# Experts of a routed feed-forward on one Trainium2 core: rows by indirect DMA instead of one-hot matmuls

## The chip, the cores and the metric

The kernel runs on one core of one Trainium2 chip. The metric is the device time of one execution in microseconds (us). The kernel before was timed three times: 1356.18, 1359.33 and 1361.95 us, median 1359.33. One execution was also profiled.

## What is computed

One layer of a Perceiver: cross-attention of 512 latents on 8192 context rows, self-attention, and a feed-forward with eight experts. Only the last part is touched by the change. Each of the 512 tokens goes to one expert of eight (of its two best, the one of the higher number), with the weight `wi` of that expert's softmax score:

```python
for i in range(n_exp):
    wi = wf[:, i:i + 1]
    h = jax.nn.relu(xf * wi @ w1[i] + b1[i])
    y = h @ w2[i] + b2[i]
    out = jnp.where(wi > 0, y, out)
...
x = x + _L0_ffn_ref(_layernorm(x, axis=-1), ...)
```

`xf` is 512 x 512, `w1[i]` 512 x 2048, `w2[i]` 2048 x 512, all float32.

## The kernel before

`feed_forward` (L1258) has two blocks; between blocks all engines wait for each other. The first, the **routing** (L1318 to L1453), normalises the rows, computes the gate on TensorE (L1342), and on VectorE (DVE), in some sixty small steps that wait for one another, finds each token's expert, its weight and its slot `pos`. The slots are sorted by expert and cut into tiles of 128 that hold one expert each; here there are eight tiles. The tile's expert stands in `table` (L1438). From then on SyncE (SP) issues the first eight weight loads (L1333).

The second block, the **experts**, is a loop over the tiles. The weights of an expert are eight chunks of 128 x 2048 floats (1 MB), four of w1 and four of w2, in eight buffers `raw[0..7]`. Products of full float32 precision are made of three passes at fp32r: each operand is split into a high part (a cast) and a low part (what the cast lost), and high x high, high x low and low x high are added in PSUM (`three`, L1567). A tile goes like this:

- ScalarE (ACT) casts chunk i to `wh` (`high`, L1722). DVE subtracts to get `wl` (`low`, L1647), but for the chunks in `POOL_LOW` = 1, 3, 7 GpSimd (POOL) does (L1524). `wh` and `wl` have four slots, so chunk 4+i takes the slot of chunk i once TensorE has used it.
- TensorE (PE) gathers the tile's rows with a one-hot matrix `perm` (L1555: eight matmuls, high and low rows), ACT copies them (L1727), PE transposes them (L1563), DVE splits them (L1659, L1661).
- PE makes four first products (12 matmuls each, w1 chunks 0 to 3; chunk 0's at the end of the tile before). ACT copies each out of PSUM (`hs`, L1746), PE transposes it (L1599), ACT adds b1 and applies ReLU in four pieces (L1738), DVE splits the result (`hT_h` L1681, `hT_l` L1683).
- PE makes four second products (w2 chunks 4 to 7) into bank 4. DVE adds b2 (L1702) and splits the sum (L1704, L1706); PE scatters it with the transposed one-hot matrix `permT` (L1639); DVE adds the four parts to the rows of `x` (L1709).

After the loop one DMA stores `x` (L1803). The order on each engine is written out by hand; every wait is on a semaphore. POOL's turn in the loop is `low` 7, the load of b1, `low` 1 and 3 of the next tile, the load of b2. SP loads a chunk again as soon as its `low` is done (L1503), so the loads run up to a tile ahead.

Of the kernel before, what the change touches and what calls it, by code (L numbers as in the profile page):

```python
# [12 lines left out]
P = 128  # L13
# [1244 lines left out]
def feed_forward(s, d, x, x_out):  # L1258
# [5 lines left out]
    with ExitStack() as ctx:  # L1264
# [6 lines left out]
        xn = sb("xn3", [P, NT, C])  # L1271
        xh, xl = sb("xs_h", [P, NT, C], F32R), sb("xs_l", [P, NT, C], F32R)
        pos = sb("pos", [P, NT])
        slot = sb("slot", [P, 1])
        table = sb("table", [1, TILES + 1], I32)
        iota = sb("iota", [P, P])
        w1 = [sb(f"w1_{i}", [P, NC, 512]) for i in range(HC)]
        w2 = [sb(f"w2_{i}", [P, 4, C]) for i in range(HC)]
        b1, b2 = sb("b1", [P, HID // P]), sb("b2", [P, C])
        loaded, table_done = sem("r_loaded"), sem("table_done")  # L1280
# [3 lines left out]
        w1_d = d["w1"].rearrange("e (k p) h -> e p k h", p=P)  # L1284
        w2_d = d["w2"].rearrange("e (j p) n -> e p j n", p=P)

        def chunk(e, i):

            if i < HC:
                return w1_d[bass.ds(e, 1), :, :, i * 512:i * 512 + 512].squeeze(0)  # L1290
            return w2_d[bass.ds(e, 1), :, 4 * (i - HC):4 * (i - HC) + 4, :].squeeze(0)


        with ExitStack() as rc:
            def rb(name, shape, dt=F32):
                return rc.enter_context(nc.sbuf_tensor(name, shape, dt))

            xnT = rb("xnT3", [P, NC, T])
            gw, gb = rb("gate_w", [P, NC, E]), rb("gate_b", [P, E])
# [10 lines left out]
            step, lg_made, shifted, exped, rank_made, oh_ready, scaled, xh_done = \  # L1310
                [rc.enter_context(nc.semaphore(n)) for n in ("r_step", "lg_made", "shifted", "exped", "rank_made",
                                                             "oh_ready", "xw_scaled", "xh_done")]
# [5 lines left out]
            with nc.Block() as block:  # L1318

                @block.sync  # L1320
                def _(sp):
# [3 lines left out]
                    sp.dma_start(iota[:, :], d["iota"].partition_broadcast(P)).then_inc(loaded, 16)  # L1325
                    sp.dma_start(slot[:, :], d["slots"]).then_inc(loaded, 16)
                    sp.dma_start(iota8[:, :], d["iota"][0:E].partition_broadcast(P)).then_inc(loaded, 16)
                    sp.dma_start(iotaT[:, :], d["iota"][0:TILES].partition_broadcast(P)).then_inc(loaded, 16)

                    sp.wait_ge(table_done, 1)  # L1330
# [5 lines left out]
                def _(pe):  # L1336
                    s.ln.tensor_turn(pe, 2, xn)
                    pe.wait_ge(loaded, 112)
                    s.ln.wait_kept(pe, 1)
                    for t in range(NT):  # L1340
                        for k in range(NC):
# [8 lines left out]
                              stop=True).then_inc(rank_made, 1)  # L1350

                @block.scalar
                def _(act):
# [4 lines left out]
                    for t in range(NT):  # L1358

                        act.wait_ge(scaled, t + 1)  # L1360
                        act.copy(xh[:, t, :], xn[:, t, :]).then_inc(xh_done, 1)

                @block.gpsimd
                def _(pool):
                    for t in range(2):
                        pool.wait_ge(xh_done, t + 1)
                        pool.tensor_tensor(xl[:, t, :], xn[:, t, :], xh[:, t, :].bitcast(F32), ALU.subtract)

                @block.vector
                def _(dve):  # L1370
# [68 lines left out]
                    for t in range(NT):  # L1439

                        dve.tensor_scalar(xn[:, t, :], xn[:, t, :], wt[:, t:t + 1], None, ALU.mult)\
                           .then_inc(scaled, 1)
# [8 lines left out]
                    for t in range(2, NT):  # L1451
                        dve.wait_ge(xh_done, t + 1)
                        dve.tensor_tensor(xl[:, t, :], xn[:, t, :], xh[:, t, :].bitcast(F32), ALU.subtract)  # L1453


        with ExitStack() as ec:
# [7 lines left out]
            POOL_LOW = (1, HC - 1, WC - 1)  # L1464
            perm = eb("perm", [P, NT, P], F32R)
            permT = eb("permT", [P, NT, P], F32R)
            posB = eb("pos_row", [P, T])
            xr = eb("xg_rows", [P, C])
            xg = [eb(f"xg_{i}", [P, NC, P], F32R) for i in "hl"]
            hs = [eb(f"hs{i}", [P, 512]) for i in range(2)]  # L1470
            hf = [eb(f"hf{i}", [P, 4, P]) for i in range(2)]
            hT = [eb(f"hT_{i}", [P, HID // P, P], F32R) for i in "hl"]
            y, yh, yl = eb("y", [P, C]), eb("yh", [P, C], F32R), eb("yl", [P, C], F32R)
            wh = [eb(f"wsplit_h{i}", [P, 4, 512], F32R) for i in range(WS)]
            wl = [eb(f"wsplit_l{i}", [P, 4, 512], F32R) for i in range(WS)]
            b1_in, b2_in = esem("b1_in"), esem("b2_in")
# [15 lines left out]
            with nc.Block() as block:  # L1492
# [54 lines left out]

                @block.tensor
                def _(pe):
                    def gather(it):  # L1550

                        pe.wait_ge(perm_done, it * NT + NT)
                        for t in range(NT):
# [285 lines left out]
```

## Time and profile before

| | |
|---|---|
| median of three runs | 1359.33 us |
| profiled execution: its time, its span | 1359.79 us, 1358.2 us |
| experts: from the first sum y to the last | 1104.5 to 1342.5 us |
| PE, DVE, ACT, POOL busy, share of the span | 88, 82, 63, 23% |

The span runs from the first to the last instruction; positions below are us from its start. A view of lines gives a group of equal instructions with their number, busy time and mean length. The view in order of time gives start and length. The chain of waits follows the work that ended last back from the end. A busy PE is not PE at its peak, since matmuls overlap.

### The profile page before, as it was taken

Reading aid. Unit: us, or ns where it says so; the run is one execution under the profiler, and the core shown is the slowest. Engines: PE = TensorE matmul, PEld = TensorE weight load, DVE = VectorE, ACT = ScalarE, POOL = GpSimd, SP = SyncE. Lnnn points to the kernel's source line nnn. Section 1 sums busy time; section 2 is a strip of 40 time slices with the busy share of each in tenths; the row PEclk is TensorE's granted clock in tenths of the full one; section 3 lists DMA queues with packets and bytes.
Section 4 is the critical chain, followed back from the end, with each engine's and each line's share of the span. In section 5 each row is a group of like instructions: output and inputs, shape, how many; then the busy total and the mean of one; then the engine's idle time right before and its main releaser. Section 6 shows DMA issues by size and latency. Waiting matters only on the chain. (4 is left out here: it accounts for less than half of the span.)

```text
span 1358.2 us, 17811 instructions
## 1 busy us (share of the span) xinstructions
PE 1190.2 (88%) x6018; PEld 740.3 (55%) x6018; DVE 1113.5 (82%) x1027; ACT 852.0 (63%) x1126; POOL 308.0 (23%) x153
## 2 busy tenths in 40 slices
PE   6699999999999999999999997586783588888885
PEld 4455555555555555555555542275543466666664
DVE  4498988988898898898898888946945689999997
ACT  3377776777677777777777775215721656666663
POOL 2010110010010010011011001425710444444444
PEclk9799999999999999999999999788875899999999
DMA  6834334433433434334433331438001967777671
GB/s 218 214 88 117 90 92 115 108 89 98 116 93 99 102 93 116 91 89 114 109 89 96 93 94 36 167 76 173 1 0 40 363 238 266 246 248 264 247 247 49
DMA packets 96198, 179.35 MB, mean 132 GB/s; under 512 B 12112, under 2 KB 12640, under 8 KB 96160
## 3 DMA queue, kind: packets, MB, share of 16 engines
q1 hardware_dynamic: 94192, 173.29, 44.1%
q0 software_dynamic: 1968, 5.58, 1.8%
q8 instruction: 21, 0.34, 0.1%
q14 instruction: 17, 0.14, 0.0%
HBM read 97.04 MB, written 2.10 MB: 73 GB/s over the span
## 5 line engine op out<-in xcount | busy, mean ns | idle before, releaser
L519 DVE TENSOR_TENSOR den_acc<-den_acc,probs 128x2048 f32<-128x2048 f32 x192 | 468.6, 2440 | 109.0 <-ACT probs L398 103.7
L398 ACT ACTIVATE probs<-psum 128x1024 f32<-128x1024 f32 x384 | 375.8, 1028 | 168.0 <-PE psum L300 166.6
L300 PE MATMUL psum<-wide,k_stack 128*128 128x512 f32 x1024 | 340.1, 415 | 28.8 <-ACT probs L398 18.0
L300 PEld LDWEIGHTS psum<-wide,k_stack 128*128 128x128 f32 x1024 | 172.5, 189 | 194.2 <-issue 105.6
L169 POOL TENSOR_TENSOR ctx_l<-ctx_raw,ctx_h 128x512 fp32r<-128x512 f32 x48 | 80.7, 1684 | 646.2 <-ACT ctx_h L402 646.2
L337 PE MATMUL psum<-probs,v 128*32 128x512 f32 x1536 | 191.1, 600 | 0.0
L1722 ACT CAST wsplit_h<-w 128x2048 fp32r<-128x2048 f32 x68 | 129.3, 1917 | 59.6 <-PE psum L1571 59.5
L1524 POOL TENSOR_TENSOR wsplit_l<-w,wsplit_h 128x2048 fp32r<-128x2048 f32 x26 | 133.0, 5118 | 142.0 <-ACT wsplit_h L1722 141.8
L519 DVE TENSOR_TENSOR den_acc<-den_acc,x 128x2048 f32<-128x2048 f32 x64 | 146.0, 2282 | 0.1
L398 ACT ACTIVATE x<-psum 128x1024 f32<-128x1024 f32 x128 | 131.2, 1028 | 7.1
L1647 DVE TENSOR_TENSOR wsplit_l<-w,wsplit_h 128x2048 fp32r<-128x2048 f32 x42 | 103.4, 2461 | 1.4 <-ACT wsplit_h L1722 1.3
L283 PE MATMUL psum<-wv_h,ctx_h 128*128 128x512 f32 x192 | 76.7, 400 | 12.0 <-DVE wv_l L479 12.0
L337 PEld LDWEIGHTS psum<-probs,v 128*32 128x32 f32 x1536 | 36.9, 108 | 84.3 <-issue 84.0
L1681 DVE CAST hT_h<-hf 128x512 fp32r<-128x512 f32 x32 | 79.7, 2491 | 0.0
L1571 PE MATMUL psum<-wsplit_h,hT_h 128*128 128x512 f32 x128 | 56.0, 438 | 27.0 <-DVE hT_l L1683 26.4
L286 PE MATMUL psum<-ctx_h,wk_h 128*128 128x512 f32 x192 | 76.6, 399 | 0.0
L283 PE MATMUL psum<-wv_l,ctx_h 128*128 128x512 f32 x192 | 76.4, 398 | 0.0
L283 PE MATMUL psum<-wv_h,ctx_l 128*128 128x512 f32 x192 | 76.0, 396 | 0.0
L286 PE MATMUL psum<-ctx_h,wk_l 128*128 128x512 f32 x192 | 75.8, 395 | 0.0
L286 PE MATMUL psum<-ctx_l,wk_h 128*128 128x512 f32 x192 | 75.6, 394 | 0.0
L337 PE MATMUL psum<-x,v 128*32 128x512 f32 x512 | 66.6, 592 | 0.0
L1571 PE MATMUL psum<-wsplit_h,xg_h 128*128 128x512 f32 x132 | 54.6, 413 | 8.8 <-DVE wsplit_l L1647 3.7
(215 smaller groups left out, 1726.6 us busy)
## 6 DMA issues: line engine op xcount, KB each, us to landing
w<-in_w SPq DMA_DIRECT2D x68, 1024.0 KB, 7.1
k_stack<-k_split SPq DMA_DIRECT2D x512, 128.0 KB, 2.7
ctx_raw<-in_ctxT SPq DMA_DIRECT2D x16, 768.0 KB, 4.7
b<-in_b POOLq DMA_DIRECT2D x9, 256.0 KB, 3.4
wide<-qh SPq DMA_DIRECT2D x8, 256.0 KB, 6.8
q_stack_s<-qh_s SPq DMA_DIRECT2D x8, 256.0 KB, 5.4
q_stack_s<-ql_s SPq DMA_DIRECT2D x8, 256.0 KB, 5.8
k_stack_s<-khl_s POOLq DMA_DIRECT2D x8, 256.0 KB, 10.9
```

The costliest lines, as they stand in the source:

```text
L169: pool.tensor_tensor(cl[par][:, k, :], craw[:, k, :], ch[par][:, k, :].bitcast(F32), ALU.subtract).then_inc(cl_done, 1)
L283: last = pe.matmul(bank(ps, 6), c[:, k, cols], w[:, k, :], start=(m == 0), stop=(m == 8))
L286: last = pe.matmul(bank(ps, 7), w[:, k, cols], c[:, k, :], start=(m == 0), stop=(m == 8))
L300: last = pe.matmul(sbank(j), ks[:, g, j, c * P:c * P + P], qs[:, j, g, :], start=True, stop=True)
L337: last = pe.matmul(ps[D * j:D * j + D, (4 + g % 2) * 512:(5 + g % 2) * 512], vb[par][:, c, hd:hd + D], pr[i % RING][:, j, :], start=(c == ...
L398: act.activation(pr[i % RING][:, 2 * pair:2 * pair + 2, :], ps[:, pair * 1024:pair * 1024 + 1024], ACT.Exp).then_inc((ea_done, eb_done)[pa ...
L519: dve.tensor_tensor(dacc[:, g, :, :], dacc[:, g, :, :], pr[i % RING][:, :, :], ALU.add).then_inc(den_added, 1)
L1524: pool.tensor_tensor(wl[i % WS][:, :, :], raw[i][:, :, :], wh[i % WS][:, :, :].bitcast(F32), ALU.subtract).then_inc(wl_pool, 1)
L1571: mm = pe.matmul(out, x[a][:, xcols, :], w[b], start=(first and m == 0), stop=(last and m == 2))
L1647: dve.tensor_tensor(wl[i % WS][:, :, :], raw[i][:, :, :], wh[i % WS][:, :, :].bitcast(F32), ALU.subtract).then_inc(wl_dve, 1)
L1681: dve.tensor_copy(hT[0][:, part, :], hf[i % 2][:, :, :]).then_inc(hh_kept, 1)
L1722: act.copy(wh[i % WS][:, :, :], raw[i][:, :, :]).then_inc(wh_done, 1)
```

## The change

Slots, experts and tiles stay as they were. What changes:

- **Routing.** One more small matmul turns the slots round: `read_at`, `write_at` and `slot_weight` hold for each slot its token's row (512 and up, which the scatter leaves out, for an empty slot of `write_at`) and weight. The rows of `x` and of the normalised `xn` are stored to HBM (`x_d`, `xn_d`), b1 and b2 are split by POOL and stored as two rows each. The multiplication by the weight and the split of the rows are gone.
- **Rows.** POOL gathers the tile's rows of `x_d` (to `res`) and the next tile's rows of `xn_d` (to `xr`) by indirect DMA; ACT applies the weight (`scale`). The sum of the second products and `res` goes to the output by an indirect scatter. `gather`, `perm`, `permT`, the scatter matmuls and the last store are gone.
- **Biases.** PE adds a bias as a thirteenth matmul of a product: `pick` has ones in two rows, `brow` holds the bias's high and low part in two rows, which POOL loads each tile.
- **ReLU.** ACT writes `hT_h` straight from PSUM, one instruction of 128 x 512 for each chunk in place of four; DVE makes `hT_l` from PSUM and `hT_h`.
- **Weights** lie in HBM chunk by chunk, 8 KB to a partition, in place of four pieces of 2 KB. `POOL_LOW` is 3 and 7; DVE takes `low` 1.

The diff, cut to its core:

```diff
-            if i < HC:
-                return w1_d[bass.ds(e, 1), :, :, i * 512:i * 512 + 512].squeeze(0)
-            return w2_d[bass.ds(e, 1), :, 4 * (i - HC):4 * (i - HC) + 4, :].squeeze(0)
+            return d["w12"][bass.ds(e, 1), i, :, :, :].squeeze(0)
...
+                    sp.dma_start(iota[:, :], d["iota_m"].partition_broadcast(P)).then_inc(loaded, 16)
+                    sp.dma_start(tok[:, :], d["token"]).then_inc(loaded, 16)
+                    sp.dma_start(marks[:, :], d["marks"].partition_broadcast(P)).then_inc(loaded, 16)
+                    sp.dma_start(x_d.rearrange("(t p) c -> p t c", p=P), x[:, :, :]).then_inc(rows_out, 16)
                     sp.dma_start(iota8[:, :], d["iota"][0:E].partition_broadcast(P)).then_inc(loaded, 16)
                     sp.dma_start(iotaT[:, :], d["iota"][0:TILES].partition_broadcast(P)).then_inc(loaded, 16)
 
+                    sp.wait_ge(s.ln.xn_done, 3 * NT)
+                    sp.dma_start(xn_d.rearrange("(t p) c -> p t c", p=P), xn[:, :, :]).then_inc(rows_out, 16)
...
+                    sp.wait_ge(rows_out, 32)
+                    sp.wait_ge(bias_out, 64)
                     sp.wait_ge(table_done, 1)
                     e = sp.value_load(table[0:1, 0:1], min_val=0, max_val=E - 1)
                     for i in range(WC):
...
+                    for t in range(NT):
+                        pe.wait_ge(put_done, t + 1)
+                        last = pe.matmul(ps[:, 1536:1536 + 2 * TILES], put[:, t, :],
+                                         what[:, t, :, :].rearrange("p a b -> p (a b)"),
+                                         start=(t == 0), stop=(t == NT - 1))
+                    last.then_inc(slots_made, 1)
...
-            POOL_LOW = (1, HC - 1, WC - 1)
...
+            POOL_LOW = (HC - 1, WC - 1)
...
+                    first = biases(slice(0, 1))
+                    pool.wait_ge(bias_out, 64)
+                    load_biases(*first)
+                    pool.memset(xs[:, :], 0.0).then_inc(scaled, 1)
+                    pool.wait_ge(slots_done, 3)
+                    pool.wait_ge(rows_out, 32)
+                    pool.wait_ge(scaled, 1)
+                    pool.tensor_copy(read_now[:, 0:1], read_at[:, 0:1]).then_inc(place_now, 1)
+                    pool.tensor_copy(weight_now[:, :], weight[:, 0:1]).then_inc(place_now, 1)
+                    pool.wait_ge(place_now, 2)
+                    pool.indirect_dma_start(xr[:, :], **at(xn_d, 0)).then_inc(rows_in, 16)
                     low(0, HC - 1)
                     with pool.Fori(0, tiles(pool)) as it:
+
+                        pool.tensor_copy(read_now[:, 1:2], read_at[:, bass.ds(it, 1)]).then_inc(place_now, 1)
+                        pool.tensor_copy(write_now[:, :], write_at[:, bass.ds(it, 1)]).then_inc(place_now, 1)
+
+                        pool.wait_ge(scaled, it + 2)
+                        pool.tensor_copy(read_now[:, 0:1], read_at[:, bass.ds(it + 1, 1)]).then_inc(place_now, 1)
+                        pool.tensor_copy(weight_now[:, :], weight[:, bass.ds(it + 1, 1)]).then_inc(place_now, 1)
+                        pool.wait_ge(place_now, it * 4 + 6)
+                        step()
+                        pool.indirect_dma_start(res[:, :], **at(x_d, 1)).then_inc(before_in, 16)
+                        pool.indirect_dma_start(xr[:, :], **at(xn_d, 0)).then_inc(rows_in, 16)
...
+                        following = biases(bass.ds(it + 1, 1))
+
+                        pool.wait_ge(w2_used, it * HC + HC + 1)
+                        pool.wait_ge(bias_out, 64)
+                        load_biases(*following)
+
+                        pool.wait_ge(y_done, it + 2)
+                        step()
+                        pool.indirect_dma_start(out, bass.IndirectOffsetOnAxis(ap=write_now[:, 0:1], axis=0), y[:, :],
+                                                None, bounds_check=T - 1, oob_is_err=False).then_inc(out_done, 16)
                         low(it + 1, HC - 1)
-                        pool.wait_ge(y_done, it + 1)
-                        pool.dma_start(b2[:, :], b2_src).then_inc(b2_in, 16)
+                        pool.wait_ge(out_done, it * 16 + 16)
 
...
+                        if i == 0:
+                            pe.wait_ge(b_in, it * 32 + 32)
+                        pe.matmul(bank(ps, i % 2), pick[:, :], brow[:, i * 512:i * 512 + 512], start=True, stop=False)
...
+                        pe.wait_ge(y_done, it + 1)
+                        pe.matmul(bank(ps, 4), pick[:, :], brow[:, HID:], start=True, stop=False)
...
-
-                        pe.wait_ge(pt_kept, it + 2)
-                        pe.wait_ge(yl_done, it + 1)
-                        for t in range(NT):
-                            for i, part in enumerate((yh, yl)):
-                                last = pe.matmul(bank(ps, sc_bank[t]), permT[:, t, :], part[:, :],
-                                                 start=(i == 0), stop=(i == 1))
-                            last.then_inc(sc_made, 1)
...
+                    dve.memset(y[:, 0:1], 0.0).then_inc(y_done, 1)
                     low(0, 0)
...
-                    dve.tensor_copy(posB[:, :], bank(ps, 4)).then_inc(pt_kept, 1)
                     keep(0)
+                    low(0, 1)
                     low(0, 2)
...
-                            dve.wait_ge(hf_kept, it * HC + i + 1)
-                            dve.tensor_copy(hT[0][:, part, :], hf[i % 2][:, :, :]).then_inc(hh_kept, 1)
+                            turned = bank(ps, 2 + i % 2).rearrange("p (k n) -> p k n", n=P)
                             dve.wait_ge(hh_kept, it * HC + i + 1)
-                            dve.tensor_tensor(hT[1][:, part, :], hf[i % 2][:, :, :], hT[0][:, part, :].bitcast(F32),
-                                              ALU.subtract).then_inc(hl_kept, 1)
...
-                        dve.tensor_scalar(permT[:, :, :].rearrange("p t n -> p (t n)"), posB[:, :], slot[:, 0:1], None,
-                                          ALU.is_equal).then_inc(pt_kept, 1)
-                        dve.tensor_scalar(slot[:, :], slot[:, :], float(P), None, ALU.add).then_inc(pos_down, 1)
-                        dve.tensor_scalar(pos[:, :], pos[:, :], -float(P), None, ALU.add).then_inc(pos_down, 1)
-                        dve.wait_ge(pos_down, it * 2 + 2)
-                        place(it + 1)
+                            dve.scalar_tensor_tensor(hT[1][:, part, :], turned, 0.0, hT[0][:, part, :].bitcast(F32),
+                                                     ALU.max, ALU.subtract).then_inc(hl_kept, 1)
+
...
                         low(it + 1, 0)
-
+                        low(it + 1, 1)
                         keep(it + 1)
...
+                        dve.wait_ge(before_in, it * 16 + 16)
+                        dve.wait_ge(place_now, it * 4 + 3)
+                        dve.tensor_tensor(y[:, :], bank(ps, 4), res[:, :], ALU.add).then_inc(y_done, 1)
                         low(it + 1, 2)
...
+                    def scale(it):
+
+                        act.wait_ge(rows_in, it * 16 + 16)
+                        act.activation(xs[:, :], xr[:, :], ACT.Copy, scale=weight_now[:, 0:1]).then_inc(scaled, 1)
...
-                                last = act.activation(hf[i % 2][:, q, :],
-                                                      ps[:, (2 + i % 2) * 512 + q * P:(2 + i % 2) * 512 + q * P + P],
-                                                      ACT.Relu, bias=b1[:, j:j + 1])
-                            last.then_inc(hf_kept, 1)
-
-                        act.wait_ge(b1_in, it * 16 + 16)
+                            act.activation(hT[0][:, 4 * i:4 * i + 4, :].rearrange("p q n -> p (q n)"),
+                                           bank(ps, 2 + i % 2), ACT.Relu).then_inc(hh_kept, 1)
+
...
+                                relu(i - 1)
+                            if i == 1:
+
+                                act.wait_ge(xg_made, it + 1)
+                                scale(it + 1)
+                        relu(HC - 1)
...
+        "w12": np.ascontiguousarray(np.concatenate(
+            [f("L0_ffn_w1").reshape(8, 4, P, 4, 512).transpose(0, 3, 2, 1, 4),
+             f("L0_ffn_w2").reshape(8, 4, 4, P, 512).transpose(0, 1, 3, 2, 4)], axis=1)),
```

How the order moves. On POOL, in the loop; rows name the engine's instructions with the line, ISA and REGISTER_ALU rows being waits and counters. Before, one turn from the low part of chunk 7 (done just above) to the end:

```order
L1528 ISA
L1528 TENSOR_LOAD table
L1528 ISA x2
L1541 ISA
L1542 ISA [waits hf_kept]
L1542 DMA b1<-in_b1c 128x16
L1523 ISA
L1524 TENSOR_TENSOR wsplit_l1<-w1_1,wsplit_h1 128x2048 [waits wh_done]
L1523 REGISTER_ALU
L1524 TENSOR_TENSOR wsplit_l3<-w1_3,wsplit_h3 128x2048 [waits wh_done]
L1546 ISA [waits y_done]
L1546 DMA b2<-in_b2 128x512
```

With the change the turn begins with four copies of one column, a sum of one column and two gathers, ahead of the low part of chunk 7 (which follows):

```order
L1595 COPY read_now<-read_at 128x1
L1596 REGISTER_ALU
L1596 COPY write_now<-write_at 128x1
L1598 REGISTER_ALU
L1599 ISA [waits scaled]
L1599 COPY read_now<-read_at 128x1
L1600 REGISTER_ALU
L1600 COPY weight_now<-slot_weight 128x1
L1601 REGISTER_ALU
L1579 TENSOR_TENSOR spare<-eps 128x1 [waits place_now]
L1603 DMA rows_before<-x2_d,read_now 128x512
L1604 DMA rows<-xn_d,read_now 128x512
```

and it ends, after that low part, with the biases, the scatter and the low part of chunk 3:

```order
L1574 DMA bias_rows<-b1_d 2x2048
L1575 ISA
L1575 DMA bias_rows<-b2_d 2x512
L1579 TENSOR_TENSOR spare<-eps 128x1 [waits y_done]
L1614 DMA out<-y,write_now 512x512
L1561 ISA
L1562 TENSOR_TENSOR wsplit_l3<-w1_3,wsplit_h3 128x2048 [waits wh_done]
L1617 ISA
L1593 REGISTER_ALU [waits out_done]
```

The low part of chunk 1 has gone to DVE; three indirect DMAs, four copies and two sums of one column have come to POOL, and its turn now waits for the scatter to land (`out_done`).

On ACT, in the first half of a tile's turn: the casts of chunks 4 to 6. Before:

```order
L1722 CAST wsplit_h0<-w2_0 128x2048 [waits h_made,w_in4]
L1745 REGISTER_ALU
L1746 COPY hs1<-psum 128x512 [waits h_made]
L1722 CAST wsplit_h1<-w2_1 128x2048 [waits h_made,w_in5]
L1738 ACTIVATE hf0<-psum,b1 128x128 [waits ht_made]
L1738 ACTIVATE hf0<-psum,b1 128x128 x3
L1745 REGISTER_ALU
L1746 COPY hs0<-psum 128x512 [waits h_made]
L1722 CAST wsplit_h2<-w2_2 128x2048 [waits h_made,w_in6]
```

Now:

```order
L1757 COPY hs1<-psum 128x512 [waits h_made]
L1737 CAST wsplit_h1<-w2_1 128x2048 [waits h_made,w_in5]
L1752 ACTIVATE hT_h<-psum 128x512 [waits ht_made]
L1763 REGISTER_ALU
L1741 ISA [waits xg_made]
L1742 ACTIVATE rows_weighted<-rows,weight_now 128x512 [waits rows_in]
L1756 REGISTER_ALU
L1757 COPY hs0<-psum 128x512 [waits h_made]
L1737 CAST wsplit_h2<-w2_2 128x2048 [waits h_made,w_in6]
```

Between the ReLU of chunk 0 and the copy of product 2 stands the weighting of the next tile's rows, which waits for their gather (`rows_in`); before, the rows' copy stood among the four casts at the end of the turn.

## Rows read from the trace of the kernel before

**Rows 1.** The page: span, and busy time of each engine.

```profile
span 1358.2 us, 17811 instructions
...
PE 1190.2 (88%) x6018; PEld 740.3 (55%) x6018; DVE 1113.5 (82%) x1027; ACT 852.0 (63%) x1126; POOL 308.0 (23%) x153
```

**Rows 2.** Busy time by stretch: us, then PE, PEld, DVE, ACT, POOL, PEclk, DMA share, GB/s.

```profile
1050.00:1074.00 24.00, 9.03 (x30) 6.45 (x31) 12.74 (x19) 10.12 (x8) 7.79 (x5) 0.67 1.04 388
1105.20:1139.10 33.90, 29.48 (x134) 22.85 (x133) 32.39 (x31) 22.48 (x30) 16.28 (x5) 1.00 0.67 230
```

**Rows 3.** Lines of DVE from 1060 to 1352 us: xcount, busy, mean ns, idle before.

```profile
L1647 DVE TENSOR_TENSOR wsplit_l<-w,wsplit_h 128x2048 fp32r<-128x2048 f32 x42 | 103.4, 2461 | 1.4 <-ACT wsplit_h L1722 1.3
L1681 DVE CAST hT_h<-hf 128x512 fp32r<-128x512 f32 x32 | 79.7, 2491 | 0.0
```

**Rows 4.** Chain of waits from 1106 us: start, length, what.

```profile
1116.79 0.35 DVE hT_h L1681
...
1121.03 2.28 DVE wsplit_l L1647
1123.32 4.79 DVE hT_h L1681
```

**Rows 5.** DVE in order of time from 1208 us: start, length.

```profile
1212.38 3.16 DVE L1647 TENSOR_TENSOR wsplit_l<-w,wsplit_h 128x2048 fp32r<-128x2048 f32 x1
...
1225.64 4.86 DVE L1681 CAST hT_h<-hf 128x512 fp32r<-128x512 f32 x1
...
1240.13 0.68 DVE L1702 TENSOR_TENSOR y<-psum,b 128x512 f32<-128x512 f32 x1
```

**Rows 6.** POOL in order of time from 1205 us.

```profile
1208.78 4.62 POOL L1524 TENSOR_TENSOR wsplit_l<-w,wsplit_h 128x2048 fp32r<-128x2048 f32 x1 [7.75 <-ACT wsplit_h L1722]
...
1224.49 5.73 POOL L1524 TENSOR_TENSOR wsplit_l<-w,wsplit_h 128x2048 fp32r<-128x2048 f32 x1 [10.59 <-ACT wsplit_h L1722]
1230.15 0.56 POOL L1542 DMA_DIRECT2D b<-in_b1c  x1
```

**Rows 7.** POOL and DVE in the routing, in order of time.

```profile
1048.17 2.80 POOL L1367 TENSOR_TENSOR xs_l<-xn,xs_h 128x512 fp32r<-128x512 f32 x2 [53.54 <-ACT xs_h L1361]
...
1048.75 1.04 DVE L1447 SCALAR_TENSOR_TENSOR route<-cum,route 128x32 f32<-128x32 f32 x1
```

**Rows 8.** POOL at the start of the span, in order of time.

```profile
0.89 0.10 POOL L238 MEMSET eps<- 128x1 f32 x1 [0.29 <-POOLq L1832]
```

**Rows 9.** Lines of ACT from 1060 to 1352 us.

```profile
L1722 ACT CAST wsplit_h<-w 128x2048 fp32r<-128x2048 f32 x68 | 129.3, 1917 | 59.6 <-PE psum L1571 59.5
...
L1746 ACT COPY hs<-psum 128x512 f32<-128x512 f32 x32 | 19.0, 595 | 30.9 <-PE psum L1571 30.8
```

**Rows 10.** Tiles b1 and b2: ns min/median/max of an issue, and from issue to landing.

```profile
L1546 POOL DMA_DIRECT2D b<-in_b x8: 566/566/566, 1110.9 to 1348.8; - x8
...
DMA to landing us min/median/max: 1.8/3.4/5.8
```

**Rows 11.** Tile y: its eight sums, first and last start.

```profile
L1702 DVE TENSOR_TENSOR y<-psum,b x8: 680/692/694, 1104.5 to 1342.5; 128x512 f32<-128x512 f32 x8
```

**Rows 12.** From 1021 us in order of time: routing, start of the experts.

```profile
1028.48 7.00 PE L1342 MATMUL psum<-gate_w,xnT 128*128 128x8 f32 x32 [1.37 <-DMA iotaT<-in_iota]
...
1047.81 12.60 SPq L1333 DMA_DIRECT2D w<-in_w  x8
...
1060.99 0.48 DVE L1665 MEMSET pos_row<- 128x512 f32 x1 [8.22 <-PEq L1318]
...
1062.11 0.63 POOL L1533 DMA_DIRECT2D b<-in_b1c  x1 [11.14 <-issue]
...
1068.90 0.50 PE L1571 MATMUL psum<-wsplit_h,xg_h 128*128 128x512 f32 x1 [1.70 <-DVE xg_l L1661]
```

**Rows 13.** The last DVE instruction, in order of time.

```profile
1348.63 2.35 DVE L1647 TENSOR_TENSOR wsplit_l<-w,wsplit_h 128x2048 fp32r<-128x2048 f32 x1
```

**Rows 14.** The last issue of SP, in order of time.

```profile
1353.50 0.39 SPq L1803 DMA_DIRECT2D out<-x  x1
```

More of the change, by code:

```diff
@@ L1463, in feed_forward @@
             WS = HC
[L1464 to L1468 removed]
+            POOL_LOW = (HC - 1, WC - 1)
+            xr, xs = eb("rows", [P, C]), eb("rows_weighted", [P, C])
+            res, y = eb("rows_before", [P, C]), eb("y", [P, C])
+            read_now, write_now = eb("read_now", [P, 2], I32), eb("write_now", [P, 1], I32)
@@ L1546, in _ @@
-                        pool.dma_start(b2[:, :], b2_src).then_inc(b2_in, 16)
+                        pool.wait_ge(out_done, it * 16 + 16)
                 @block.tensor
                 def _(pe):
-                    def gather(it):
-                        pe.wait_ge(perm_done, it * NT + NT)
-                        for t in range(NT):
-                            for i, part in enumerate((xh, xl)):
-                                last = pe.matmul(bank(ps, 5), perm[:, t, :], part[:, t, :],
-                                                 start=(t == 0 and i == 0), stop=(t == NT - 1 and i == 1))
-                        last.then_inc(xr_made, 1)
@@ L1569, in three @@
                         w = (wh[i % WS][:, q, :], wl[i % WS][:, q, :])
                         for m, (a, b) in enumerate(((0, 0), (0, 1), (1, 0))):
-                            mm = pe.matmul(out, x[a][:, xcols, :], w[b], start=(first and m == 0),
-                                           stop=(last and m == 2))
+                            mm = pe.matmul(out, x[a][:, xcols, :], w[b], start=False, stop=(last and m == 2))
                         return mm
@@ L1648, in low @@
                                           ALU.subtract).then_inc(wl_dve, 1)
-                    def place(it):
-                        for t in range(NT):
-                            dve.tensor_scalar(perm[:, t, :], iota[:, :], pos[:, t:t + 1], None, ALU.is_equal)\
-                               .then_inc(perm_done, 1)
                     def keep(it):
@@ L1796, in layer @@
         attention.close()
-        feed_forward(s, d, x1, x1)
-        done = ctx.enter_context(nc.semaphore("out_done"))
-        with nc.Block() as block:
-            @block.sync
-            def _(sp):
-                sp.dma_start(out.rearrange("(t p) c -> p t c", p=P), x1[:, :, :]).then_inc(done, 16)
-                sp.wait_ge(done, 16)
+        feed_forward(s, d, x1, out)
 def kernel(**inputs):
```

195 lines of the change are left out of this document (93 added, 102 removed).

## The prediction

> **What bounds the kernel now.** I read the page first: no engine is full over the span, PE has 88% and DVE 82% [rows 1]. Such means mix stages, so the second view is the busy time by stretch. While the first weights come in, DMA has a share of 1.04 at 388 GB/s; in a tile's turn it has 0.67 at 230 GB/s, so the loop does not wait for HBM, and DVE is the fullest engine, 32.4 of 33.9 us [rows 2]. The turn of a tile is what the eight sums `y` are apart: 1104.5 to 1342.5 us over seven turns, 34.0 us each [rows 11].
>
> What fills DVE? By line, 42 low parts of 2461 ns and 32 casts `hT_h` of 2491 ns, for a quarter of the elements [rows 3]. The reader should stop there. The chain of waits shows the same cast at 0.35 us and at 4.79 us, two of each kind in a tile [rows 4]. Side by side with POOL the reason appears: the cast that starts at 1225.64 and takes 4.86 us ends with the low part that POOL began at 1224.49 and ended at 1230.22; that one took 5.73 instead of 4.62 because it had first waited for the DVE low part that ended at 1225.72; and the DVE low part of 1212.38, 3.16 us in place of 2.28, waited until POOL's ended at 1213.40 [rows 4, 5, 6]. So DVE and POOL take turns: an instruction of DVE with two inputs from SBUF, or a cast from SBUF to SBUF, and one of POOL exclude each other for their whole length, and who waited goes next. Size does not protect: a DVE step on 32 elements took 1.04 us while POOL ran [rows 7]. The sums `y`, with one input in PSUM, always take 0.68 to 0.69 [rows 5, 11].
>
> **The loop, part by part.** The ReLU from PSUM removes the four `hT_h` casts, 79.7 us in all or 10 us a tile [rows 3]. `permT`, `perm`, the splits of `y` and the four additions to `x` go too. DVE gains one low part, 2.28 us. POOL loses one of three. So DVE needs six low parts (13.7), four `hT_l`, `xg_h`, `xg_l` and `y` at 0.7 like `y` before [rows 11] (4.9): 18.6 us. The time in which the two exclude each other is 13.7 + 2 x 4.6 = 22.9 us a tile. PE loses 16 of some 134 matmuls a tile and gets 5: 29.5 x 123/134 = 27.1 us [rows 2]. The 8.4 MB of weights and 0.8 MB of rows would take 23.7 us at 388 GB/s. All of this is below 34, and by it the gain would be 7 us a tile.
>
> What is late next is a ring through POOL. Its turn begins with small copies of indices and two gathers, and these come only after its low part 3 of the turn before, which comes after the scatter, which waits for `y`. ACT stands still in the middle of its turn for the gather's rows (the weighting), and behind the weighting are queued the copy of product 2, the cast of chunk 6, ReLU 1, the copy of product 3 and the cast of chunk 7; PE waits for those copies, POOL's low part 7 for the last cast. Around the ring, with durations from the rows:
>
> - POOL's low part 7: 4.6 [rows 6].
> - DVE's low parts 0 and 1 have queued behind it: 2 x 2.3; then `xg_h`, `xg_l`, `y` at 0.7: 6.7.
> - POOL's sum of one column, which stands ahead of the scatter, reads SBUF; DVE goes from `y` straight to low part 2, so it waits 2.3.
> - Issue of the scatter, c. Low part 3: 4.6.
> - DVE's low part 4 has waited for that and goes first: 2.3. Then five instructions of one column, 0.1 each like POOL's smallest [rows 8]: 0.5.
> - Two gathers issued, 2c. The second lands: 3.4 from issue as the median of the biases, less their issue of 0.57 [rows 10]: 2.8.
> - ACT: weighting, copy, cast, ReLU, copy, cast: 4 x 0.6 + 2 x 1.9 = 6.2 [rows 9].
> - After ReLU 1 DVE has `hT_l` and low part 6 to do, 3.0, while ACT needs 2.5 to the end of cast 7; low part 7 waits the other 0.5.
>
> The sum is 30.5 + 3c. No row shows the issue of an indirect DMA. From below it is a direct one, 0.57; a gain beyond that is excluded, since the same 128 rows are written down and indices are read on top. From above I bound it by what a DVE low part can add, 0.57 + 2.3 = 2.9. I take 0.9, near the direct one, as the nearest row. The ring is then **33.2 us**, against 34.0: seven turns give 5.6 us. So the 10 us of casts are nearly given back, to POOL's waits and to ACT's.
>
> The Trainium skill (DMA: Bandwidth & Descriptors, Anatomy of one DMA) gives a DMA issued from GpSimd a fixed 2.0 us plus its bytes over 436 GB/s, an estimate of 2.6 us for 256 KB. The trace has 3.4 in the median. By the page each turn would be 0.8 us shorter and the forecast 5.6 us lower.
>
> The rest of the loop hangs on this ring, and I cost it at nothing: PE's bias matmuls (PE has 6 us of slack, and if the ring opened they would cost 1.1 us a tile); the bias loads, issued after low part 7 and landed some 5 us later, when PE comes from the last second product and DVE from `xg_l` 6.0 us after low part 7; and the weights' new order, since a chunk's load has most of a turn. ReLU in one instruction saves ACT time four times; the one on the ring is counted.
>
> **Before and after the loop.** SP issues four more transfers ahead of the one that the gate's matmuls already wait 1.37 us for, one of them 1 MB of `x`: between 4 x 0.4 [rows 14] and that plus 2.7 for 1 MB at 388 GB/s; I take 3 us, and it moves the table and the loads. The routing block ended with SP's eighth load issue, 1047.81 + 12.60 = 1060.4 [rows 12], held by a full queue. With a quarter of the pieces I take it that this hold goes; then DVE's slot work ends the block, which loses six instructions on the rows and gains some fifteen small steps and a matmul: about 1056. From there to the first product: 1.1 to POOL's first issue as before [rows 12], two bias issues 1.2, a memset and copies 0.9, gather 0.9, landing 5.2 (the longest, 5.8, since the queues are full of weights, less its issue) [rows 10], weighting, cast, low part and row split 0.6 + 1.9 + 2.3 + 1.4. That is 1071.5, against 1068.9 [rows 12]: **+2.6 us**. If SP is still held the block opens at 1063.4 and it is +10.
>
> At the end the last `y` starts at 1342.5 and the span ends at 1358.2, 15.7 later, since four additions, a low part, the store's issue at 1353.5 and its landing follow [rows 1, 11, 13, 14]. With the change: `y` 0.7, wait 2.3, step and scatter 1.0, low part 3 4.6, under which the scatter lands, and 1.0 to leave (between 0.3 and the 2.5 from DVE's last instruction to SP's issue [rows 13, 14]): 9.6. That is **-6.1 us**.
>
> Sum: 2.6 - 5.6 - 6.1 = -9.1 on the profiled execution's 1359.8 us, which is 0.5 above the median of the runs: **1351 us**.
>
> **Rivals.** First, **the small instructions of POOL do not wait** for DVE. For it: no row shows a POOL instruction of one column beside DVE; against it, POOL's low part waited and a DVE step of 32 elements did [rows 6, 7]. The ring then loses 2.3 at the copies, and at the scatter 1.0 (low part 3 waits for low part 2 instead): 29.9 a turn, -23 us, 1328.
>
> The Trainium skill (SBUF — State Buffer, Who interferes with whom) speaks of GpSimd instructions that read SBUF, of whatever size, and says that who comes second fully blocks. The trace agrees for the sizes it has (3.16 for 2.28 us); by the page this rival falls.
>
> Second, the other side: **the gathers wait too**. POOL reads the indices from SBUF when it makes a gather. At that moment DVE has just done `hT_l` 0 and starts low part 5. If the reading is excluded like a copy, the ring is 2.2 longer, 35.4 a turn, +15 us: 1367. An issue of 1.6 instead of 0.9 does the same without any wait (3 x 0.7), both together give about 1382. For it: three issues and a landing lie on the ring, and each has no row; against it, POOL's direct DMAs begin at once beside DVE (0.56 to 0.57 each time) [rows 6, 10]. It decides from 1.3 us a turn on (9.1/7): there the kernel is no faster than before.
>
> Third, **the ring is open**: gathers so early that ACT never waits, PE bounds with 27.1: -43 us, 1308. Against it: the order within POOL's turn. And the weights' new order may change no transfer at all: then the hold of SP stays, 7 us, and the result is about 1358, within the forecast's reach.
>
> **How the numbers follow.** The forecast's case has 0.48; alone it reaches from 1342 (c at 0.57) to 1361 (c at 1.3, or SP held). The small instructions not waiting 0.20, the gathers waiting or dear 0.27, the open ring 0.05. A measurement can tell 0.5% from no change, 6.8 us: 1352.5 and 1366.1. Faster: 0.23 of the forecast's case, 0.20, 0.05: 0.48. The same: 0.22 and 0.05 of the second rival: 0.27. Slower: 0.03 and 0.22: 0.25. The range, 1324 to 1378, leaves out the open ring, the ends of both other rivals and little else.
>
> **What would show it.** Right: `hT_l` always 0.7; ACT's idle time ahead of the weighting, ended by a gather's landing, some 4 us a tile; POOL's sum of one column starting when DVE's low part 2 ends, its first copy when low part 4 ends; sums `y` 33 us apart; the issue of a gather near 0.9. Wrong: ACT never idle for rows; sums `y` under 31 or over 35 us apart; gathers of over 1.3 us; a first product later than 1076 us.

## The result, and the profile after

The changed kernel takes 1386.09 us (median of 4 runs, 1381.39 to 1390.17) against 1357.87 before: 1.020 times, 95% interval 1.016 to 1.0245. It is slower by 28 us; the forecast said faster by 9, and its range ended at 1378.

```profile
span 1379.5 us, 17522 instructions
## 1 busy us (share of the span) xinstructions
PE 1170.1 (85%) x5929; PEld 731.6 (53%) x5929; DVE 1032.1 (75%) x899; ACT 833.4 (60%) x1026; POOL 337.4 (24%) x225
```

DVE has lost 81 us of busy time [rows 1], the 10 us a tile that the forecast gave the casts, and no engine is full. Busy time of one turn (us, then PE, PEld, DVE, ACT, POOL, PEclk, DMA share, GB/s), and the sums `y`:

```profile
1105.90:1142.90 37.00, 27.92 (x120) 22.34 (x119) 20.85 (x13) 19.67 (x17) 20.61 (x13) 0.86 0.64 234
```

```profile
L1725 DVE TENSOR_TENSOR y<-psum,rows_before x8: 680/686/693, 1106.5 to 1367.0; 128x512 f32<-128x512 f32 x8
```

DVE had 32.4 of 33.9 us [rows 2] and has 20.9 of 37.0. The sums are 260.5 / 7 = 37.2 us apart, not 34.0 [rows 11] and not the forecast 33.2.

For the head, the two executions are laid side by side from the first load of the routing, since attention ahead of it took 6.5 us less in the execution profiled after. Before, and then after, in order of time:

```profile
1021.55 0.37 SPq L1322 DMA_DIRECT2D gate_w<-in_gate_w  x1
```

```profile
1015.05 0.37 SPq L1329 DMA_DIRECT2D gate_w<-in_gate_w  x1
...
1025.01 7.00 PE L1362 MATMUL psum<-gate_w,xnT 128*128 128x8 f32 x32 [4.16 <-DMA iotaT<-in_iota]
...
1044.43 4.18 SPq L1353 DMA_DIRECT2D w<-in_w  x8
...
1050.42 0.63 POOL L1574 DMA_DIRECT2D bias_rows<-b_d  x1 [30.27 <-issue]
...
1053.10 1.07 POOL L1591 DMA_INDIRECT rows<-xn_d,read_now  x1 [0.51 <-POOL weight_now L1589]
...
1061.52 0.72 ACT L1742 ACTIVATE rows_weighted<-rows,weight_now 128x512 f32<-128x512 f32 x1 [12.23 <-DMA rows<-xn_d,read_now]
...
1068.33 0.63 PE L1633 MATMUL psum<-wsplit_h,xg_h 128*128 128x512 f32 x1
```

From that load to the first product it was 47.35 us and is 53.28 (+5.9); from there to the first `y` 35.6 and 38.2 (+2.6); seven turns take 260.5 for 238.0 (+22.5); from the last `y` to the end 12.5 for 15.7 (-3.2). Together +27.8, near the 28.2 between the medians.

The ring, in one turn. POOL, then DVE, then ACT, in order of time (a row with x2 groups two instructions):

```profile
1107.25 2.17 POOL L1579 TENSOR_TENSOR spare<-eps 128x1 f32<-128x1 f32 x1 [5.68 <-DVE y L1725]
1109.58 1.07 POOL L1614 DMA_INDIRECT out<-y,write_now  x1 [0.16 <-issue]
1110.66 4.65 POOL L1562 TENSOR_TENSOR wsplit_l<-w,wsplit_h 128x2048 fp32r<-128x2048 f32 x1
1115.23 2.28 POOL L1595 COPY read_now<-read_at 128x1 int32 x1
...
1118.29 2.89 POOL L1603 DMA_INDIRECT rows_before<-x_d,read_now  x1
1121.49 0.95 POOL L1604 DMA_INDIRECT rows<-xn_d,read_now  x1 [0.30 <-issue]
1133.09 5.06 POOL L1562 TENSOR_TENSOR wsplit_l<-w,wsplit_h 128x2048 fp32r<-128x2048 f32 x1 [10.65 <-ACT wsplit_h L1737]
1138.10 0.57 POOL L1574 DMA_DIRECT2D bias_rows<-b_d  x1
...
1144.85 2.17 POOL L1579 TENSOR_TENSOR spare<-eps 128x1 f32<-128x1 f32 x1 [5.64 <-DVE y L1725]
```

```profile
1107.08 2.28 DVE L1691 TENSOR_TENSOR wsplit_l<-w,wsplit_h 128x2048 fp32r<-128x2048 f32 x1
1112.02 5.45 DVE L1691 TENSOR_TENSOR wsplit_l<-w,wsplit_h 128x2048 fp32r<-128x2048 f32 x1 [2.65 <-ACT wsplit_h L1737]
...
1117.99 2.30 DVE L1691 TENSOR_TENSOR wsplit_l<-w,wsplit_h 128x2048 fp32r<-128x2048 f32 x1
1130.77 0.69 DVE L1712 SCALAR_TENSOR_TENSOR hT_l<-psum,hT_h 128x512 fp32r<-128x512 f32 x1 [10.48 <-ACT hT_h L1752]
...
1137.67 4.83 DVE L1691 TENSOR_TENSOR wsplit_l<-w,wsplit_h 128x2048 fp32r<-128x2048 f32 x2 [1.10 <-ACT wsplit_h L1737]
```

```profile
1127.24 0.72 ACT L1742 ACTIVATE rows_weighted<-rows,weight_now 128x512 f32<-128x512 f32 x1 [11.76 <-DMA rows<-xn_d,read_now]
```

POOL's sum of one column takes 2.17 us, the rest of DVE's low part 2; its first copy 2.28, all of low part 4, which itself had waited (5.45) for POOL's low part 3; the three copies behind the first take 0.17 to 0.18 each. The first gather starts when DVE has begun low part 5 (1117.99 to 1120.29) and takes 2.89, the second 0.95. Then ACT stands still for 11.76 us until the rows are in, and with it PE (busy 27.9 of 37.0 us; its granted clock is 0.86 in the mean of this turn).

### The profile page after: what moved, and what is told of

Same layout as the page of the kernel before. It is cut to its first block and busy times, and to the rows that moved or that the text cites. A ratio compares the mean times of both kernels' runs of the same rounds, so it can differ in the third digit from the quotient of the medians.

```text
span 1379.5 us, 17522 instructions
## 1 busy us (share of the span) xinstructions
PE 1170.1 (85%) x5929; PEld 731.6 (53%) x5929; DVE 1032.1 (75%) x899; ACT 833.4 (60%) x1026; POOL 337.4 (24%) x225
## 2 busy tenths in 40 slices
DMA packets 73190, 183.92 MB, mean 133 GB/s; under 512 B 13659, under 2 KB 14427, under 8 KB 64430
## 5 line engine op out<-in xcount | busy, mean ns | idle before, releaser
L1691 DVE TENSOR_TENSOR wsplit_l<-w,wsplit_h 128x2048 fp32r<-128x2048 f32 x51 | 148.0, 2918 | 43.1 <-ACT wsplit_h L1737 43.1
L1562 POOL TENSOR_TENSOR wsplit_l<-w,wsplit_h 128x2048 fp32r<-128x2048 f32 x17 | 82.5, 4850 | 100.7 <-ACT wsplit_h L1737 100.7
L1712 DVE SCALAR_TENSOR_TENSOR hT_l<-psum,hT_h 128x512 fp32r<-128x512 f32 x32 | 22.0, 687 | 92.2 <-ACT hT_h L1752 92.2
L1658 PE MATMUL psum<-ident,hs 128*128 128x128 f32 x128 | 23.3, 312 | 68.5 <-ACT hs L1757 68.5
L1742 ACT ACTIVATE rows_weighted<-rows,weight_now 128x512 f32<-128x512 f32 x9 | 6.5, 721 | 102.4 <-DMA rows<-xn_d,read_now 102.4
```

The lines of the kernel that those rows point to most:

```text
L1562: pool.tensor_tensor(wl[i % WS][:, :, :], raw[i][:, :, :], wh[i % WS][:, :, :].bitcast(F32), ALU.subtract).then_inc(wl_pool, 1)
L1691: dve.tensor_tensor(wl[i % WS][:, :, :], raw[i][:, :, :], wh[i % WS][:, :, :].bitcast(F32), ALU.subtract).then_inc(wl_dve, 1)
```

## Experiments

All times are medians; "the changed kernel" is 1386.09. First, does the turn go around that ring, or is it the transfers, or PE's clock? The rows' gather was taken out of it:

```diff
+ # behind load_biases, ahead of the wait for y; the gather and its copies leave the head of the turn
+ pool.wait_ge(scaled, it + 3)
+ pool.tensor_copy(read_now[:, 0:1], read_at[:, bass.ds(it + 2, 1)])
+ pool.tensor_copy(weight_now[:, :], weight[:, bass.ds(it + 2, 1)])
...
+ step(1)
+ pool.indirect_dma_start(xr[:, :], **at(xn_d, 0))
```

> The gather of the rows (with its two copies of indices) goes from the head of POOL's turn to behind the biases, one tile earlier: rows of tile it+2 are asked for in the turn of tile it, while POOL only waits for y. Theory (the turn is the ring through POOL, and ACT's idle time for the rows is a link of it): ACT no longer waits for rows, the ring opens, and PE bounds with some 27 us at full clock; with POOL's remaining head (copies 2.5, gather of the old rows 2.9 behind low part 3) somewhere between 27.5 and 31 us from y to y against 37.2, so 43 to 68 us less than the changed kernel: 1318 to 1343, clock in the loop back near 1.0. Rival 1 (the transfers bound the loop: 128 rows of 2 KB beside the weights): the rows only wait elsewhere, y stays over 35 us apart, 1370 or more. Rival 2 (PE's lower clock, 0.85 in the loop, bounds it): y stays near 36, clock still 0.85.

1303.04 us, 0.960 times the kernel before (0.955 to 0.965): 83 us less than the changed kernel (43 to 68 were expected), and faster than both. One of its turns, and its sums:

```profile
1105.90:1132.50 26.60, 25.58 (x123) 20.84 (x122) 21.82 (x13) 19.71 (x17) 22.29 (x14) 1.00 0.92 342
```

```profile
L1736 DVE TENSOR_TENSOR y<-psum,rows_before x8: 680/680/691, 1102.9 to 1289.4; 128x512 f32<-128x512 f32 x8
```

26.6 us apart, at 342 GB/s and full clock: both rivals fall, and the clock is full again where PE no longer stands still. All three indirect DMAs are still made in every turn: the place of the gather in POOL's order, and not the gathering by DMA as such, cost the time.

The links, one by one. The two gathers change places:

```diff
- pool.indirect_dma_start(res[:, :], **at(x_d, 1)).then_inc(before_in, 16)
  pool.indirect_dma_start(xr[:, :], **at(xn_d, 0)).then_inc(rows_in, 16)
+ pool.indirect_dma_start(res[:, :], **at(x_d, 1)).then_inc(before_in, 16)
```

> The two gathers change places: the rows that ACT waits for are asked for first. Theory: the second issue, 0.95 with 0.30 ahead of it, leaves the ring, whoever goes first waits for DVE: y 35.9 apart instead of 37.2, 9 us less, about 1377. Rival (both transfers share the queue and land together): nothing changes, 1386.

1379.43, sums 36.4 apart (1109.8 to 1364.8): 0.8 us a turn of the 1.25. The sign is the theory's. Part of the rest is the landing: from the end of the issue to the weighting it takes 5.1 us in the mean of six turns, 4.8 in the changed kernel.

DVE's low part 5 waits until both gathers are made:

```diff
+ pool.memset(mark[:, :], 0.0).then_inc(issued, 1)    # behind the gathers
  for i in range(HC):                                 # DVE
+     if i == 1:
+         dve.wait_ge(issued, it + 1)
```

> DVE holds back its low part 5 until POOL has made both gathers (a memset of POOL behind them tells it); nothing else is moved. Theory (the first gather's 2.89 us are 0.95 of its own and 2 us of waiting for low part 5, which has the SBUF): the gather takes about 1.0, low part 5 comes 2 us later, which nothing on the ring waits for; y 35.2 to 35.6 apart, 11 to 14 us less: 1372 to 1375, although a wait was added. Rival (making a gather of these rows simply takes 2.9): the gather stays at 2.9 and y at 37.2 or a little more, 1386 to 1400.

1367.47, sums 34.5 apart. Its gathers:

```profile
1155.03 1.02 POOL L1604 DMA_INDIRECT rows_before<-x_d,read_now  x1
1156.35 0.95 POOL L1605 DMA_INDIRECT rows<-xn_d,read_now  x1 [0.30 <-issue]
```

1.02 for 2.89: the making of a gather waits for DVE as a copy does, and an added wait made the kernel 19 us faster. The turn fell by 2.7, more than the 1.6 to 2.0 expected. The rest is the landing: 1156.35 + 0.95 to 1161.12 is 3.8 us, and over six turns it takes 3.5 to 4.4 (mean 4.0) in place of 4.2 to 5.8 (mean 4.8). Why it lands sooner was not followed.

The loop's loads move an eighth of their bytes:

```diff
- sp.dma_start(raw[i][:, :, :], chunk(e, i))
+ sp.dma_start(raw[i][0:16, :, :], chunk(e, i)[0:16])
```

> The loop's loads of weights move 16 of 128 partitions, so seven eighths of their bytes are left out (the products of later tiles use old weights in the other partitions). Theory (the gathers land late because they share the DMA engines with 8.4 MB of weights a turn): from its issue to its landing the rows' gather takes 3.8 us in every turn, as in the last turn, which loads nothing, instead of 5.1 to 6.2; y some 35.5 apart, about 1374. Rival (a gather of single rows behind another one takes that long by itself): landing and turn stay.

1369.97 (one run), sums 35.3 apart. POOL and ACT, in order of time:

```profile
1123.48 0.95 POOL L1604 DMA_INDIRECT rows<-xn_d,read_now  x1 [0.30 <-issue]
```

```profile
1127.15 0.72 ACT L1742 ACTIVATE rows_weighted<-rows,weight_now 128x512 f32<-128x512 f32 x1 [9.27 <-DMA rows<-xn_d,read_now]
```

From the end of the issue to the weighting 2.7 us (2.3 to 3.1 over the turns), against 4.8 in the turn shown before (1122.44 to 1127.24): the weights' transfers add 2 us to a landing. The rival falls.

The order of the weights, alone on the kernel before, and taken back on the changed one:

```diff
- return w1_d[bass.ds(e, 1), :, :, i * 512:i * 512 + 512].squeeze(0)    # and w2_d
+ return d["w12"][bass.ds(e, 1), i, :, :, :].squeeze(0)
```

> The kernel before, with the new order of the weights in HBM and nothing else. Theory (the order takes away SP's hold and changes nothing in the loop, which does not wait for weights): the eight issues take some 4.2 us as in the changed kernel, not 12.6; the expert block opens 5 to 7 us sooner, y stays 34.0 apart; 1351 to 1354. Rival (the first weights bound the head anyway): 1358.

1349.88, 0.995 times (0.9927 to 0.9972): the first `y` comes 10 us sooner after the routing's first load (72.97 for 82.95; the expectation had 5 to 7), the sums stay 34.0 apart (1089.4 to 1327.3).

> The changed kernel with the old order of the weights. Theory: the eight issues hold SP for some 12 us again, the block opens 8 us later, and the first gather lands sooner after its issue (fewer weights left ahead of it), so the first product 5 to 8 us later; in the loop the shorter pieces may add up to 0.5 us to each landing: 1391 to 1397. Rival (order of no weight): 1386.

1399.03. SP is held 12.60 us, the first `y` comes 5.4 later, and the sums are 38.2 apart, a full 1.0 more:

```profile
1132.73 0.95 POOL L1609 DMA_INDIRECT rows<-xn_d,read_now  x1 [0.30 <-issue]
```

```profile
1139.51 0.72 ACT L1747 ACTIVATE rows_weighted<-rows,weight_now 128x512 f32<-128x512 f32 x1 [12.33 <-DMA rows<-xn_d,read_now]
```

5.8 us to land (5.0 to 6.5 in six turns), for 4.8 (4.2 to 5.8): with the short pieces of the old order (99,302 packets in this run, 73,190 in the changed kernel, for the same 183.92 MB) the gather takes longer, by twice the 0.5 expected. The new order is thus worth some 9 us before and 13 us in the changed kernel; all the rest of the change costs 36 with the new order and 40 with the old one.

What was the casts' removal worth by itself? On the kernel before, they go from DVE to ACT:

```diff
- dve.tensor_copy(hT[0][:, part, :], hf[i % 2][:, :, :]).then_inc(hh_kept, 1)
+ act.wait_ge(hf_kept, it * HC + i + 1)                                     # behind the ReLUs of chunk i
+ act.copy(hT[0][:, 4 * i:4 * i + 4, :], hf[i % 2][:, :, :]).then_inc(hh_kept, 1)
```

> The kernel before, with the four casts hT_h of a tile on ACT (0.6 us each, from SBUF) in place of DVE; ACT has 11 us of a turn free. Nothing is gathered by DMA. Theory (the casts are 10 us a tile on DVE, the fullest engine, and the changed kernel gave that gain back to its ring through POOL): DVE falls to some 22 of 34 us, PE's 29.5 is next, y 30 to 31 apart, 21 to 28 us less: 1330 to 1337. Rival (DVE and POOL exclude each other all the same, the wait only moves from the cast to a low part): y 33 or more apart, over 1350.

1333.62, 0.984 times (0.980 to 0.988), sums 30.6 apart (1100.3 to 1314.5). The kernel before really was held by these casts.

Two attempts to shorten the ring by moving work off POOL missed. Low part 3 on DVE:

```diff
- POOL_LOW = (HC - 1, WC - 1)
+ POOL_LOW = (WC - 1,)
```

> The changed kernel with the low part of chunk 3 on DVE (2.3 us) in place of POOL (4.6). Theory: the ring loses POOL's low part 3, 4.65 us a turn; the copies now wait for DVE's low part 3 in place of 4: y 32.3 to 33.5 apart, 26 to 34 us less than the changed kernel: 1352 to 1360. Rival (DVE was bound to become full): y stays over 36, 1378 or more.

1371.32; the sums are still 36.7 apart, and most of the gain lies ahead of the first `y`. POOL, in order of time:

```profile
1141.84 2.92 POOL L1613 DMA_INDIRECT out<-y,write_now  x1 [0.16 <-issue]
1151.37 0.18 POOL L1594 COPY read_now<-read_at 128x1 int32 x1 [6.61 <-DMA out<-y,write_now]
```

The scatter now waits for DVE's low part 3 (2.92 for 1.07), and POOL stands still for its landing, which its own low part had covered. So the wait for the landing was moved behind the gathers:

```diff
  pool.indirect_dma_start(out, ...)                        # the scatter
+ index(lambda n: bass.ds(it + 1 + n, 1), it * 4 + 4, it + 3)   # copies, both gathers
  pool.wait_ge(out_done, it * 16 + 16)
+ pool.tensor_copy(write_now[:, :], write_at[:, bass.ds(it + 1, 1)])
...
```

> Low part 3 on DVE as before, and POOL no longer stands still for the scatter's landing ahead of the gathers: both gathers and their copies come right behind the scatter, and only the copy of the row numbers to write, at the end of the turn, waits for the landing. Theory (with low part 3 gone the ring ran through the scatter's landing, some 6.5 us of idle POOL, which that low part had covered): y 30 to 33 apart in place of 36.7, 1325 to 1345. Rival (what holds the ring there is DVE's queue of low parts): y stays over 35, 1360 or more.

1362.99, sums 35.0 apart: a gain of 1.7, not 4 to 7.

```profile
1138.32 2.92 POOL L1618 DMA_INDIRECT out<-y,write_now  x1 [0.17 <-issue]
1141.23 2.12 POOL L1596 COPY read_now<-read_at 128x1 int32 x1
...
1145.34 2.89 POOL L1603 DMA_INDIRECT rows<-xn_d,read_now  x1 [0.30 <-issue]
```

Scatter, copy and gather each wait for one more of DVE's low parts: work given to DVE came back as waits of POOL's small instructions.

Last, what bounds the fast version? Its five bias matmuls a tile were left out:

```diff
- pe.matmul(bank(ps, i % 2), pick[:, :], brow[:, i * 512:i * 512 + 512], start=True, stop=False)
- pe.matmul(bank(ps, 4), pick[:, :], brow[:, HID:], start=True, stop=False)
```

> The kernel with rows gathered a turn ahead, without the five matmuls a tile that add the biases; both biases are left out of the result. Theory (with the ring open PE bounds, so each matmul of 0.23 us counts): y 25.4 to 25.7 apart in place of 26.6, 7 to 9 us less than 1303: 1294 to 1297. Rival (it is POOL or DVE that bounds at 26.6): 1303.

1301.40, sums 26.8 apart (1097.7 to 1285.0): nothing. PE, busy 25.6 of 26.6 us in the row above, did not bound it. The next guess was POOL's stretch from the scatter's landing to low part 7, so the gather of the old rows left it:

```diff
  pool.indirect_dma_start(out, ...)                        # the scatter
+ pool.indirect_dma_start(res[:, :], **at(x_d, 1)).then_inc(before_in, 16)
  low(it + 1, HC - 1)
...
```

> On top of the rows a turn ahead, the gather of the old rows follows the scatter at once, ahead of low part 3, with its index copied among the others; POOL's head, between the scatter's landing and low part 7, keeps one copy. Theory after the run without biases (there the sums were 26.8 us apart with PE at 94%, so POOL's ring over the scatter's landing and the old rows is as long as PE's own work): that ring falls to some 24 to 25.5, PE with the biases bounds at 26.0 to 26.6: 1297 to 1303. Rival (the ring only changes its links): 1303 or more.

> The same without the five bias matmuls; both biases are left out of the result. Theory (POOL's ring out of the way, PE bounds, and each bias matmul counts 0.23): y 25.0 to 25.7 apart, 7 us less than the kernel with both gathers early and the biases: 1290 to 1296. Rival (something else bounds at 26.7): the same time with and without the biases, about 1301.

1311.94 with the biases and 1312.95 without; the sums are 27.9 apart in both. This guess was wrong too. Where the gather now stands:

```profile
1212.16 1.03 POOL L1623 DMA_INDIRECT out<-y,write_now  x1 [0.16 <-issue]
1213.49 0.98 POOL L1625 DMA_INDIRECT rows_before<-x_d,read_now  x1 [0.31 <-issue]
1214.49 4.64 POOL L1564 TENSOR_TENSOR wsplit_l<-w,wsplit_h 128x2048 fp32r<-128x2048 f32 x1
```

It puts 0.31 + 0.98 = 1.29 us ahead of low part 3, and the turn grew from 26.64 to 27.93, by 1.29. So low part 3 lies on the ring of the fast version. What follows it there is not product 3 on PE: PE is busy without a gap until it starts that product, 0.8 us after low part 3 has ended (1219.13). It is DVE. In the same turn, with the biases, first DVE's low parts 4 and 6, then POOL's low part 7:

```profile
1215.42 5.87 DVE L1704 TENSOR_TENSOR wsplit_l<-w,wsplit_h 128x2048 fp32r<-128x2048 f32 x1 [3.48 <-ACT wsplit_h L1750]
...
1224.61 2.28 DVE L1704 TENSOR_TENSOR wsplit_l<-w,wsplit_h 128x2048 fp32r<-128x2048 f32 x1
```

```profile
1225.37 6.02 POOL L1564 TENSOR_TENSOR wsplit_l<-w,wsplit_h 128x2048 fp32r<-128x2048 f32 x1 [4.04 <-ACT wsplit_h L1750]
```

The same low part 7 without the biases:

```profile
1226.35 6.68 POOL L1564 TENSOR_TENSOR wsplit_l<-w,wsplit_h 128x2048 fp32r<-128x2048 f32 x1 [3.38 <-ACT wsplit_h L1748]
```

DVE's low part 4 takes 5.87 for 2.28 because it waits for POOL's low part 3; low parts 5 and 6 follow without a gap beside two `hT_l`; POOL's low part 7 takes 6.02 for 4.6 because it waits for low part 6. (In the fast version itself the two take 5.04 and 5.18.) Without the biases cast 7 comes 0.65 us sooner after low part 3 has begun, low part 7 waits 0.66 longer, and it ends at the same point, 16.9 us after low part 3 began. The ring is: POOL's low part 3, DVE's low parts 4, 5 and 6, POOL's low part 7, DVE's low parts 0 and 1, `y`, POOL's wait for low part 2, the scatter, and low part 3 again. POOL and DVE, taking turns, bound the fast version. A version with low part 3 ahead of the scatter was not tried.

## Why the prediction was wrong, step by step

Its mechanism was right: DVE's 10 us were freed and given back to a ring through POOL, which it named link by link. Two links of that ring were too small, by the turn shown:

| link | forecast | measured |
|---|---|---|
| low part 7 | 4.6 (+0.5 wait) | 5.06 |
| DVE's low parts 0 and 1, `xg`, `y` | 6.7 | 6.70 |
| wait for low part 2 | 2.3 | 2.33 |
| scatter | 0.9 | 1.07 |
| low part 3 | 4.6 | 4.65 |
| wait for low part 4, copies | 2.8 | 2.98 |
| two gathers | 1.8 | 4.15 |
| landing | 2.8 | 4.80 |
| ACT to low part 7 | 6.2 | 5.85 |
| sum | 33.2 | 37.6 |

**The two gathers.** The step that failed: "against it, POOL's direct DMAs begin at once beside DVE". The forecast priced the gather by the direct DMA; the first gather waits for DVE's low part 5, as the kernel with that low part held back shows, while the direct loads of the biases, at 0.55 to 0.58, do not wait here either: the one at 1138.10 lies beside DVE's low part 0. The second rival had this wait, at 2.2 us, and gave its cause as the reading of the indices; that it is the reading, and not some other part of making the DMA, no run here shows. An issue by itself is 0.95 to 1.07, near the 0.9 taken. The Trainium skill (DMA: Bandwidth & Descriptors, SWDGE vs HWDGE vs iDMA) says that GpSimd writes a DMA's descriptors into SBUF, and that DVE locks it out of that in its 2-port perf mode; it makes no difference between direct and indirect DMAs. No run here shows whether a low part runs in that mode; the trace shows the wait for the indirect DMAs alone.

**The landing.** The step that failed: "3.4 from issue as the median of the biases, less their issue". A median over moments, some quiet, is no price for one moment. In the loop the gather lands 4.2 to 5.8 after its issue, 4.8 in the turn shown and in the mean of six; the last one, with no weights on their way, in 2.9 (1346.67 + 0.95 to 1350.49), and with an eighth of the weights in 2.7. No rival had this.

```profile
1346.67 0.95 POOL L1604 DMA_INDIRECT rows<-xn_d,read_now  x1 [0.30 <-issue]
```

```profile
1350.49 0.72 ACT L1742 ACTIVATE rows_weighted<-rows,weight_now 128x512 f32<-128x512 f32 x1 [9.93 <-DMA rows<-xn_d,read_now]
```

The Trainium skill (DMA: Bandwidth & Descriptors, Anatomy of one DMA), which the forecast set beside it with an estimate of 2.6, comes near the quiet landings only, and only from the end of their issue: from its start they take 3.7 and 3.8.

Together these two are 4.35 us a turn, 30 us over seven turns. The miss is 37 us (+27.8 for -9.1): 28 in the turns, 6 in the head, 3 at the end. (From the median of 1359.33 the forecast's -9.1 gives 1350 and not 1351; nothing hangs on it.) ACT stands still for 11.8 us and not the 4 of the forecast's signs; these two links are 4.35 of the difference, and the rest was not followed.

**The small instructions** wait, the sum 2.17 and the first copy 2.28 for one column in the turn shown, so the first rival falls. The third, the open ring (27.1, 1308), was no outcome of this order of POOL's instructions; with the rows a turn ahead it came to 26.6 and 1303, though by the low parts of POOL and DVE and not, as argued, by PE.

**The loop's costs at nothing** held: `hT_l` takes 0.69, and the bias matmuls cost nothing measurable even in the fast version.

**The head.** The table is 3.1 us later (forecast 3), and SP's hold went: eight issues in 4.18 for 12.60, so the block opens 5.2 sooner in the routing's own time (forecast 5). But the first gather lands 7.35 us after its issue, not 5.2, behind 8 MB of weights, and the rest is some 1.3 dearer: +5.9 instead of +2.6. Another 2.6 goes up to the first `y`.

**The end.** Last `y` to the end of low part 3 as forecast; then 3.8 us pass, not 1.0: -3.2 instead of -6.1. What fills them no run shows.

## What to carry to other kernels

When work leaves the fullest engine, walk the next ring in program order and put in every small instruction: here the first of each group of one-column steps waited up to 2.3 us for a low part of DVE, and the gather behind them 1.9 for the next one. A gather that nothing forces to be late belongs where its engine waits anyway, a turn ahead; moved there it was worth 83 us, while giving POOL's low part 3 to DVE was worth 15, and 23 with the landing's wait moved. And price a transfer at the moment at which it runs, not by a median.

## What the runs showed of the hardware

- An indirect DMA made by POOL takes 0.95 to 1.07 us to issue, and waits for a low part on DVE like a copy: 2.89 beside one, 1.02 when it is held back. The scatter too: 1.07 and 2.92. A direct DMA made by POOL takes 0.57 beside a low part.
- A gather of 128 rows of 2 KB lands 2.7 to 2.9 us after the end of its issue with an eighth of the weights or none on their way, 4.8 (4.2 to 5.8) beside weights in long pieces, 5.8 (5.0 to 6.5) beside the same bytes in short ones, 7.35 behind 8 MB.
- POOL's and DVE's low parts exclude each other in the changed kernels too: DVE's low part 4 takes 5.45 and 5.87 us for 2.28 behind POOL's low part 3, POOL's low part 7 takes 6.02 and 6.68 for 4.6 behind DVE's low part 6.
